# Causal attention on one core: the mask of a diagonal block as one product over 128 rows

### What is the reference?

```python
qkv = x @ Wqkv + bqkv
q, k, v = jnp.split(qkv, 3, axis=-1)              # to (b, 16, t, 8)
att = jnp.einsum('bhqd,bhkd->bhqk', q, k) * scale
causal = jnp.tril(jnp.ones((t, t), dtype=bool))
att = jnp.where(causal[None, None], att, jnp.float32(-jnp.inf))
att = jax.nn.softmax(att, axis=-1)
y = jnp.einsum('bhqk,bhkd->bhqd', att, v)
y = y.transpose(0, 2, 1, 3).reshape(b, t, c)
return y @ Wproj + bproj
```

### Which lines change?

The two-part unit matrix `idm` and the two-part `future`, each part 64 rows high, are replaced by one unit matrix and one `future` of 128 rows. The mask of a diagonal block is one product over 128 rows for each sequence in place of two over 64. The set-up on GpSimd makes only these two matrices, and the transpose of the maxima takes its unit matrix from the new tile.

```diff
-        shifted = k.sb("c_shifted", [P, 6, P], BF16, ctx=ctx)
-        idm = k.sb("c_idm", [P, 2, P], BF16, ctx=ctx)
-        future = k.sb("c_future", [P, 2, P], BF16, ctx=ctx)
+        unit = k.sb("c_unit", [P, P], BF16, ctx=ctx)
+        future = k.sb("c_future", [P, P], BF16, ctx=ctx)
...
                 pool.wait_ge(s_set, 4)
-                for n, base in enumerate((0, HALFP, -HALFP)):
-                    nc.gpsimd.affine_select(out=shifted[:, n, :], in_=zb[:, :], compare_op=ALU.not_equal, fill=1.0, base=base,
-                                            pattern=[[-1, P]], channel_multiplier=1).then_inc(s_set, 1)
-                    nc.gpsimd.affine_select(out=shifted[:, 3 + n, :], in_=zb[:, :], compare_op=ALU.is_ge, fill=MASKED, base=base,
-                                            pattern=[[-1, P]], channel_multiplier=1).then_inc(s_set, 1)
-                pool.wait_ge(s_set, 10)
-                for n, t in enumerate((idm, future)):
-                    for half, s, shift in ((0, 0, 0), (0, 1, 1), (1, 0, 2), (1, 1, 0)):
-                        at = slice(HALFP * half, HALFP * (half + 1))
-                        nc.gpsimd.tensor_copy(t[at, s, :], shifted[at, 3 * n + shift, :]).then_inc(s_set, 1)
-                pool.wait_ge(s_set, 18)
+                nc.gpsimd.affine_select(out=unit[:, :], in_=zb[:, :], compare_op=ALU.not_equal, fill=1.0, base=0,
+                                        pattern=[[-1, P]], channel_multiplier=1).then_inc(s_set, 1)
+                nc.gpsimd.affine_select(out=future[:, :], in_=zb[:, :], compare_op=ALU.is_ge, fill=MASKED, base=0,
+                                        pattern=[[-1, P]], channel_multiplier=1).then_inc(s_set, 1)
...
                         if spot == PLACE[i]:
-                            for s in range(2):
-                                for b in range(BATCH):
-                                    at = slice(HALFP * b, HALFP * (b + 1))
-                                    ins = nc.tensor.matmul(out[:, b, n * P:(n + 1) * P], idm[at, s, :], future[at, s, :],
-                                                           start=False, stop=s == 1, skip_group_check=True)
+                            for b in range(BATCH):
+                                ins = nc.tensor.matmul(out[:, b, n * P:(n + 1) * P], unit[:, :], future[:, :],
+                                                       start=False, stop=True, skip_group_check=True)
...
                     nc.tensor.transpose(tm[0:BATCH * PARTS * QT, 0:P], nparts[:, h % 2].rearrange("p b s i -> p (b s i)"),
-                                        shifted[:, 0, :]).then_inc(s_tm, 1)
+                                        unit[:, :]).then_inc(s_tm, 1)
```

More of the change, by code:

```diff
@@ L2347, in _ @@
                 pe.wait_ge(s_rest, NQK)
-                pe.wait_ge(s_set, 18)
+                pe.wait_ge(s_set, 6)
                 def group_of(h):
```

### What does the profiler show before the change?

How to read it: one execution, slowest core, us unless ns; L and a number is a source line. 1 busy time by engine, 2 the same in 40 slices (tenths; PEclk the granted TensorE clock), 3 DMA queues, 4 the chain that set the end, 5 groups by cost and what they waited for, 6 DMA issues and landing times. The chain is left out here.

```text
span 928.4 us, 16498 instructions
## 1 busy us (share of the span) xinstructions
PE 748.9 (81%) x6055; PEld 494.1 (53%) x6055; DVE 670.2 (72%) x1165; ACT 380.4 (41%) x678; POOL 382.8 (41%) x551
## 2 busy tenths in 40 slices
PE   0578887999989997678965967599999998985593
PEld 0356457788869985356533634244444443553362
DVE  7889878999977798989442348789999995361232
ACT  3223750112126602123431524078888888360251
POOL 3444016887871320444064536233333333107253
PEclk9989999999999998999797989589999999997697
DMA  3000000000000001400022123664000000012113
GB/s 84 0 1 1 1 0 1 2 1 1 1 1 2 1 1 28 143 1 1 1 82 30 40 71 110 173 117 76 10 10 9 9 10 10 7 46 52 17 41 113
DMA packets 33396, 30.28 MB, mean 33 GB/s; under 512 B 6598, under 2 KB 27654, under 8 KB 33318
## 3 DMA queue, kind: packets, MB, share of 16 engines
q1 hardware_dynamic: 29678, 22.37, 9.6%
q0 software_dynamic: 2944, 6.04, 2.7%
q10 hardware_dynamic: 696, 0.82, 0.4%
HBM read 16.89 MB, written 10.35 MB: 29 GB/s over the span
## 5 line engine op out<-in xcount | busy, mean ns | idle before, releaser
L2241 DVE TENSOR_REDUCE blockmax<-c_bank 128x8 f32<-128x1024 f32 x144 | 173.2, 1220 | 21.5 <-PE c_bank L2372 17.4
L2302 ACT ACTIVATE PT<-c_bank 128x1024 f32<-128x1024 f32 x144 | 146.9, 1027 | 37.1 <-PE c_bank L2394 34.8
L2408 PE MATMUL c_bank<-PT,V 128*9 128x256 f32 (+1 forms) x1408 | 86.9, 344 | 3.7 <-ACT OT L2294 2.6
L2365 PE MATMUL c_bank<-KA,QA 48*128 48x128 bf16 (+3 forms) x608 | 60.6, 284 | 23.5 <-ACT PT L2302 8.6
L2191 POOL TENSOR_SCALAR_AFFINE_SELECT PT<-PT 128x256 f32<-128x256 f32 x128 | 49.2, 408 | 70.1 <-ACT PT L2302 70.0
L1007 PE MATMUL sums<-prod,ident 128*128 128x128 f32 x512 | 66.4, 285 | 9.5 <-DVE prod L1080 8.6
L1007 PEld LDWEIGHTS sums<-prod,ident 128*128 128x128 f32 x512 | 61.1, 196 | 16.9 <-DVE prod L1080 13.1
L1551 POOL DMA_INDIRECT routed_results<-results_m,target_m x46 | 44.6, 970 | 56.6 <-DVE results_m L1807 53.8
L400 PE MATMUL gu_f<-gu_wT,xqT_f 128*128 128x352 f32 x128 | 47.8, 519 | 13.8 <-DVE h_f L320 11.1
L2394 PE MATMUL c_bank<-QA,KA 51*128 51x128 bf16 (+3 forms) x480 | 57.1, 301 | 1.0 <-DVE blockmax L2241 0.7
L1830 DVE TENSOR_TENSOR r_h_m<-r_silu_m,m_bank_m 128x256 f32<-128x256 f32 x46 | 19.4, 421 | 50.9 <-ACT r_silu_m L1730 50.9
(11 more groups left out here) (379 smaller groups left out, 1783.1 us busy)
## 6 DMA issues: line engine op xcount, KB each, us to landing
scaled_rows<-xs_m SPq DMA_DIRECT2D x8, 256.0 KB, 2.2
back_m<-routed_results SPq DMA_DIRECT2D x8, 256.0 KB, 3.6
qk_parts_dram<-PT SPq DMA_DIRECT2D x8, 256.0 KB, 2.7
qk_parts_dram<-PT SPq DMA_DIRECT2D x4, 384.0 KB, 3.5
QA<-qk_parts_dram SPq DMA_DIRECT2D x6, 256.0 KB, 4.5
KA<-qk_parts_dram SPq DMA_DIRECT2D x6, 256.0 KB, 6.4
m_gu<-in_rt_gate SPq DMA_DIRECT2D x1, 1024.0 KB, 5.8
m_gu<-in_rt_up SPq DMA_DIRECT2D x1, 1024.0 KB, 8.4
```

The lines of the kernel that those rows point to most:

```text
L2241: nc.vector.tensor_reduce(blockmax[:, h % 2, :, HALFQ * n:HALFQ * (n + 1)], slot_of((1, m)).rearrange("p b (n c) -> p b n c", c=P), AX.X, ...
L2302: nc.scalar.activation(PT[:, u % PRING, :, :], slot_of((0, u)), ACT.Exp, scale=SCALE).then_inc(s_pt, 1)
L2365: ins = nc.tensor.matmul(out[:, b, n * P:end * P], QA[at, h, PLACE[i] * P:(PLACE[i] + 1) * P], KA[at, h, spot * P:(spot + end - n) * P], s ...
L2408: ins = nc.tensor.matmul(O[32 * g:32 * g + DH + 1, f * P:f * P + n], V[:, b, j, h, :], PT[:, u % PRING, b, o:o + n], start=(a % len(VALUES ...
```

### How long did it take before?

| | before |
|---|---|
| median time (3 runs) | 930.08 us (929.14 to 935.39) |
| the profiled execution's own time | 930.1 us |
| its span | 928.4 us |
| busy TensorE / its weight load | 748.9 us (81%) / 494.1 us (53%) |
| busy VectorE | 670.2 us (72%) |
| busy ScalarE / GpSimd | 380.4 us (41%) / 382.8 us (41%) |

### What did the forecast say?

VectorE was taken to bound the causal-attention stage. Of 6 to 13 us of TensorE time saved on masks, a third to a half, 3.5 us, was counted as showing, with nothing from the set-up: 926.5 us, between 920 and 932.5.

### What happened to the run time?

Run time went up by 0.67%.

The kernel became slower: a median of 938.71 us (927.68 to 943.86) against 930.83 us for the kernel before. The ratio is 1.0067, with a 95% interval of 1.0046 to 1.0087, or 6.2 us of 930.8 (0.0067 x 930.8). A few disturbed runs stand in the medians and not in the ratio.

The account below looks back on a forecast made before the run.

Parts of the forecast that it names:

- TensorE's mask products end VectorE's waits: Causal attention: of VectorE's 21.5 us idle before its reductions, 17.4 us is ended by the last mask product.
- VectorE sets the pace: Causal-attention stage: VectorE's 144 reductions of 1220 ns, put at 173.2 us, set the time, not TensorE.
- The set-up worth nothing: GpSimd set-up: over 3 us of copies and selections go, but the first cast waited 1.66 us for VectorE; gives nothing.
- Two tall products stream as long as two pairs: Diagonal-block mask: if array halves already work side by side, streaming time stays; only two weight loads and two issues go.
- 0.05 to 0.1 us saved a block: Mask products on TensorE: this saving over 128 blocks gives 6 to 13 us, a third to a half of it showing.
- The case against: Tall mask weights can't load beside 48-row products: 0.1 us more a block, 13 us, some 60% exposed, 938 us; chance 0.07.

### Why was the prediction wrong?

**The main cause.** A tall mask product (128 rows) stands between products of another shape, and each change between half-height products (up to 64 rows) and tall ones costs TensorE about 0.09 us. In the trace, a half-height product started 53 ns after a half-height one; a tall mask product started 147 ns after it, and the next product 149 to 152 ns after the last mask product. The change made two such steps around each diagonal block out of one, or out of none where half-height score products follow. Over the blocks counted that is (85 x 104 + 13 x 199) / 98 = 117 ns a block, and 128 blocks make 15 us of TensorE time. Of it 7.5 us showed between the first and the last reduction, some 1.3 us of this with a longer spell at 1.2 GHz; timed again with nearly as long a spell as before, the changed kernel lost 6.3 us there. Undone in one respect, with the two mask products cut to 64 rows and half of the mask left out, the kernel took 0.9988 of the time before (0.9961 to 1.0015). With the tall products alone, in the kernel before, it took 1.0066 beside 1.0052 for the whole change on the same chip; on another chip it took 1.0158, and why so much stays open.

The Trainium skill has the rule on its page "TensorEngine Tiling (Array Packing)", section "Tiling Modes", under Key Properties: "Changing tiling mode (not just tile) drains the TensorE", and it lists 64 x 128, 128 x 128 and 128 x 32 as different modes. By that rule the trace agrees: 147 ns across a change, 53 ns within one shape.

**What bounds the stage.** That TensorE's mask products end VectorE's waits was right: its idle time before the reductions went from 21.5 to 29.5 us. That VectorE sets the pace held by a small margin at most: in 40 us of the steady part it was busy for 36.65 us and TensorE for 37.25. At 0.1 us a block more TensorE was busy for 38.52 us and VectorE for 35.50. One sum is loose: 144 reductions of 1220 ns are 175.7 us, and the 173.2 us of the row are the time in which at least one ran.

**The set-up worth nothing.** Right as far as the runs can tell. The first cast behind it sat idle for 3.95 us in place of 1.66, and the changed kernel and the one with tall products and the old set-up took the same time within their intervals.

**Two tall products stream as long as two pairs.** Right as the possibility that the prediction named: from the first to the last mask product it is 66 ns for the two tall ones and 63 ns for the four half-height ones, which go in pairs, one for each sequence and half of the array; alone, such a pair starts 3 ns apart.

**The step that failed: 0.05 to 0.1 us saved a block.** The prediction took 0.21 us, from the mask to the value products, as the time of the four mask products, and expected two weight loads and issues fewer to shorten it. In fact 63 ns of it are the products' spacing and 143 ns the step to the values' shape. Two loads and issues fewer took nothing off that (66 ns for the two tall products). So the tall form had nothing to save, and the term was 0.117 us lost a block, with the opposite sign. The warning was in the trace of before: 52 ns to half-height score products and 143 ns to value products behind the same mask.

**The case against.** The prediction named, as its way to be slower, that tall weights can't be loaded beside the 48-row products in front, 0.1 us a block and 938 us in all. The size a block and the direction were those measured (117 ns; 1.0067 times 930.8 us is 937.0 us), and so, for this change, is most of the mechanism: where value products follow, 94 of the 104 ns come ahead of the mask (147 for 53), since the step to their shape was paid before as well (143 ns, now 149). What it left out is the way out of the tall shape: 152 ns for 52 where half-height score products follow. A tall product of eight columns, added to the kernel before, shows both ways: it cost 216 ns a block and 1.0202 of the time; the same product 64 rows high cost 22.5 ns and 1.0018. That all rows are in use is not the cost in itself: the second tall mask product started 66 ns after the first. The error was in the weight given to this case: its 938 us lie outside the range of 920 to 932.5 us, and the chance of 7% was for a loss of over 1%, though the trace before already held the price, 143 ns to the value products and 52 to the score products.

### What carries over to other kernels?

Count the changes between half-height and tall products along TensorE's order, not only products and columns: in a tight row of small products each such change cost about 90 ns here at 2.4 GHz, and a product of eight columns cost two of them. Not every difference in size is such a change: 48, 51 and 64 rows followed each other after 52 or 53 ns, and in another stage of both kernels (line 409) products of 128 rows and 96 columns followed those of 128 columns after 109 ns, as two of 128 columns did. A mask that uses the rows of the products around it was cheaper here in four pieces than in two tall ones. Before a time between two starts is taken as the cost of what lies between, compare it with the same piece followed by another kind of product.

### What did the runs show that was not expected?

The cost is much the same in both directions: 147 ns from 48 rows to 128 and 152 ns from 128 rows to 51, against 52 ns without a change. The step from a tall mask product to the value products takes 149 ns, though all rows are in use in both; there the columns fall from 128 to 9 and the type changes from bf16 to f32, and no run tells the two apart.

And how much of TensorE's added time shows between the first and the last reduction depends on the dose. Compare kernels that spent 25 to 26 us of this stretch at 1.2 GHz, as the kernel before did. Of 22.5 ns a block (2.9 us over 128 blocks) 1.3 us showed; of 117 ns (15 us) it was 6.1 us with the tall products alone and 6.3 us with the whole change; 55 ns fewer (7.0 us) gave back only 2.8 us. With 28.5, 30.7 and 31.7 us at 1.2 GHz the loss was 7.5 us (the whole change), 8.3 us (tall products alone) and 19.0 us (216 ns a block, 27.6 us). From 117 to 216 ns, 12.7 us of TensorE time, the stretch grew by 11.5 us (199.4 to 210.9, with 3.2 us more at 1.2 GHz): nearly all of it showed, as TensorE by then was the slower engine. And part of what a single trace shows between two kernels can be the length of a spell at the lower clock.
